# Resampling with its transposes inside a convolution, and the next batch's projections inside the closing products: a four-layer convolution chain on one Trainium2 core

## The chip, the core and the metric

The kernel runs on one NeuronCore of one Trainium2 chip. Five engines work beside each other: TensorE (PE, matrix products into the eight PSUM banks), VectorE (DVE), ScalarE (ACT), GpSimd (POOL) and SyncE (SP, which here only starts transfers). Each has its own instruction stream, and they meet only at semaphores. The metric is the device time of one launch in microseconds, the median of several runs.

## The reference, cut to what matters

The input is a batch of 8 images, 128 channels of 64 x 64 pixels (4096 pixels), in float32. Every image goes through four layers, independently of the other images:

```
layer 0: theta, phi, g = w_theta x, w_phi x, w_g x         # 64 x 4096 each
         x = x + w_last (softmax(theta^T phi) g)           # attention over 4096 pixels
layer 1: 3x3 convolution (dilation 3), 2D FFT, channel attention and a gate,
         inverse FFTs; x = x + concat(|out|, |gate|)
layer 2: y = conv3x3(x, padding 2) + b_conv + bias         # "conv2", 66 x 66
         y = upsample by 2 along H, then along W (12 taps each)
         y = leaky_relu(y, 0.2) * sqrt(2)
         x = downsample by 2 along H, then along W (12 taps each)   # 64 x 64
layer 3: q, k, v = qkv_w x; k, v = layer norm over 16 channels
         o = q (k^T v / 4096);   u = gelu(o1_w (o + x))
         out = gelu(o2_w u + x)
```

The up- and downsampling is separable, so it can be taken along either axis first.

## The kernel before

All 8 images run through one loop body, a hardware loop of 8 passes on each engine. Every engine's order is written out by hand, and each handover is a semaphore (`wait_ge`, `then_inc`). One pass has these stages on PE:

- **`prep`**: eight blocks of 512 pixels. Per block, theta (L301) and phi (L308), one float32 product of 512 columns each, then g (L318, four products of 64 columns). ACT copies each result out of PSUM rounded (L758, L760, L762), and DVE subtracts the rounded part to get the rest (L978, L983, L985). Between them PE already multiplies theta and phi for the row maxima of the softmax (`maxpass`, L330), and DVE takes the maxima (L994).
- **blocks**: the attention proper, some 340 us of a pass.
- **`conv1` to `inverse`**: layer 1.
- **`conv2`** (L532): 11 rounds of 6 output rows; 27 products of 396 columns each into one of two banks; ACT adds the bias and moves each round to `Xc` (L883).
- **`rows_first`** (L544): when all 11 rounds are there, 17 groups of up to 4 PE transposes turn the image so that rows are on the partitions. Each group is copied by ACT rounded (`XhH`, L889) and DVE keeps the rest (`XhL`, L1152). A group takes one pixel column of `Xc`, every 66th element. The last 10 upsampled rows don't fit the 128 partitions: DVE makes them with 36 multiply-adds (`Xcr`, L1142 and L1144, in three parts while conv2 runs), and 10 more transposes turn them (L552, `XrH` and `XrL`).
- **`past`**: these last rows in 11 groups of 12 channels: three products (`up`, L562 to L564), a leaky ReLU on ACT and DVE (L894, L1165), and the way down (`down`, L572); DVE keeps the result in `Zr` (L1157).
- **`resample`**: 64 groups of 2 channels. POOL gathers a group's pixels (`XgH`, `XgL`, L1392 and L1393), PE upsamples along both axes (L593 to L595, L603 to L605) and downsamples along the first (L613). Then `down_rows` (L643) downsamples along the second; ACT and DVE write the columns to `X` with a stride.
- **`keys_values`**: layer 3 up to one folded 128 x 128 matrix `GTm`.
- **`mlp`**: eight blocks of 512 pixels: first product (L710), GELU on ACT (L949, `uu`), second product (L703), DVE adds the image (L1249, `tt`), GELU on ACT (L943, `oo`). When block k of `tt` is there, SP starts the transfer that writes the output (L250) and the one that reads block k of the next image into `X` (L253).

Then every engine branches back to the loop's head (L731 on PE), where `prep` of the next image stands. `keep_warm` (L293) is a product whose result nobody reads. What orders the work around the change is thus the hand-written order, the two-bank alternations and the semaphores.

Of the kernel before, what the change touches and what calls it, by code (L numbers as in the profile page):

```python
# [7 lines left out]
CB = 64  # L8
BW = 512
# [15 lines left out]
XT = 20  # L25
FIR = 36
# [10 lines left out]
NR2 = HC // CROWS  # L37
HEADS, HD = 8, 16
# [3 lines left out]
ORDER = [0, 4, 1, 5, 2, 6, 3, 7]  # L42
# [7 lines left out]
START = 4  # L50


def chans(g):
    return min(RC, C - RC * g)

# [7 lines left out]
def build(nc, T, out):  # L63
# [3 lines left out]
    with ctx:  # L67
# [68 lines left out]
        PH2, at = place("PH2", pads_at, [128, HP2, HP2], f32r)  # L136
        PL2, _ = place("PL2", at, [128, HP2, HP2], f32r)
# [13 lines left out]
        absv, at = place("absv", at, [128, 2, BW])  # L151
        sqv, at = place("sqv", 0, [128, 2, BW])
# [12 lines left out]
        YtR, ax = place("YtR", ax, [RC * NR, 2, HU])  # L165
        XgH, at = place("XgH", at, [128, 2, 2, HC], f32r)
# [5 lines left out]
        Zr, at = place("Zr", at, [HK, 2, W - WR, C])  # L172
# [16 lines left out]
        psT = (bank[2], bank[3], bank[6], bank[7])  # L189
        psS, psA, psYH, psYL, psZ = bank[0:NS], bank[3:5], bank[5], bank[6], bank[7]  # L190
# [48 lines left out]
        def _(sp):  # L239
# [49 lines left out]
        def _(pe):  # L289
# [5 lines left out]
            def prep(b):  # L295
                for k in range(NB):
                    xk = X[:, k * BW:(k + 1) * BW]
                    pe.wait_ge(x_in[k], (b + 1) * 16)
                    if k >= 2:
                        pe.wait_ge(thL_done, b * NB + (k - 1))  # L300
                    pe.matmul(bank[k % 2][:, :], wth2[:, :], xk, start=True, stop=True).then_inc(th_ready, 1)  # L301
                    if k >= 1:
                        pe.wait_ge(phL_done, b * NB + k)
                        maxpass(b * NB, 0, 4 * k - 4)
                        maxpass(b * NB, 0, 4 * k - 3)
                    if k >= 2:
                        pe.wait_ge(phL_done, b * NB + (k - 1))
                    pe.matmul(bank[(2, 5)[k % 2]][:, :], wph2[:, :], xk, start=True, stop=True).then_inc(ph_ready, 1)  # L308
                    if k >= 1:
                        maxpass(b * NB, 0, 4 * k - 2)  # L310
                        maxpass(b * NB, 0, 4 * k - 1)
                    if k >= 2:
                        pe.wait_ge(g_done, b * NB + (k - 1))
                    else:

                        pe.wait_ge(t_done, b * NB + START)
                    for s in range(4):
                        last = pe.matmul(bank[6 + k % 2][:, s * CB:(s + 1) * CB], X[:, k * BW + s * 128:k * BW + (s + 1) * 128],  # L318
                                         wg[:, :], start=True, stop=True)
                    last.then_inc(g_ready, 1)  # L320
                pe.wait_ge(phL_done, (b + 1) * NB)
                for s in range(MC - 4, MC):
                    maxpass(b * NB, 0, s)
# [198 lines left out]
            def conv2(b):  # L522
                for r in range(NR2):
                    pe.wait_ge(p2H_done, b * NB + min((CROWS * r + CROWS - 1) // 8 + 1, NB))
                    pe.wait_ge(p2L_done, b * NB + min((CROWS * r + CROWS - 1) // 8 + 1, NB))
                    if r >= 2:
                        pe.wait_ge(c2_done, b * NR2 + (r - 1))
                    n = 0
                    for t in range(TAPS):
                        ky, kx = divmod(t, 3)  # L530
                        for wt, part in ((w3H, PH2), (w3H, PL2), (w3L, PH2)):
                            last = pe.matmul(bank[r % 2][:, 0:CROWS * HC], wt[:, t, :], part[:, CROWS * r + ky:CROWS * r + ky + CROWS, kx:kx + HC],  # L532
                                             start=n == 0, stop=n == 3 * TAPS - 1)
                            n += 1
                    last.then_inc(c2_ready, 1)


            def rows_first(b):
                pe.wait_ge(c2_done, (b + 1) * NR2)
                for q in range(17):  # L540
                    if q >= 4:
                        pe.wait_ge(xt_dve, b * XT + (q - 3))
                    for s in range(min(4, HC - 4 * q)):
                        last = pe.transpose(bank[2 + q % 4][0:HC, s * C:(s + 1) * C], Xc[:, 4 * q + s::HC], ident[:, :])  # L544
                    last.then_inc(xt_ready, 1)

                columns_ = Xcr[:, :, :, :].rearrange("p h m k -> p (h m k)")
                pe.wait_ge(fir_step, (b + 1) * FIR)
                for q in range(17, XT):
                    pe.wait_ge(xt_dve, b * XT + (q - 3))  # L550
                    for s in range(min(4, NR - 4 * (q - 17))):
                        last = pe.transpose(bank[2 + q % 4][0:HC, s * C:(s + 1) * C], columns_[:, 4 * (q - 17) + s::NR], ident[:, :])  # L552
# [3 lines left out]
            def past(b):  # L556
                def up(g):
# [3 lines left out]
                    ps = bank[g % 2][0:chans(g) * NR, 0:HU]  # L561
# [14 lines left out]
                pe.wait_ge(xt_dve, (b + 1) * XT)  # L576
                for g in range(NRG + 2):
# [897 lines left out]
```

## Time and profile before

| | us |
|---|---|
| median of 3 runs | 6200.29 (6199.23 to 6203.70) |
| the profiled execution's own time | 6204.04 |
| its span, first to last instruction | 6202.2 |
| PE busy in it | 5896.1 (95%) |
| DVE busy | 4304.6 (69%) |
| ACT busy | 3734.1 (60%) |
| POOL busy | 3030.4 (49%) |

One pass of the loop takes 771 us, and the passes look alike: prep of the fourth image begins at 2341.0 us, that of the fifth at 3114.3. The stage rows below are from that fourth pass and the turn to the fifth. A busy share is an average over stages; what bounds a stage is read from that stage. PEclk is the granted TensorE clock of a stretch, where 1.00 is 2.4 GHz and 0.50 is 1.2 GHz.

### The profile page before, as it was taken

How to read it: one execution, taken by the hardware profiler on the slowest of the kernel's cores; microseconds unless marked ns; L12 is line 12 of the kernel's file. 1: busy time of each engine (PE TensorE's matmuls, PEld its weight loads, DVE VectorE, ACT ScalarE, POOL GpSimd, SP SyncE). 2: the span in 40 equal slices, each digit the busy share in tenths (PEclk: the TensorE clock that was granted, in tenths of full speed). 3: DMA queues.
4: the chain of work that ended last, by engine and by line, in shares of the span. 5: the costliest groups of instructions: out<-in, count | busy, mean ns of one | idle time of the engine just before them, and what ended most of it. 6: DMA issues, size and time to landing. Idle time of an engine off the chain costs nothing.

```text
span 6202.2 us, 127119 instructions
## 1 busy us (share of the span) xinstructions
PE 5896.1 (95%) x37248; PEld 4628.8 (75%) x37248; DVE 4304.6 (69%) x8430; ACT 3734.1 (60%) x7131; POOL 3030.4 (49%) x3196
## 2 busy tenths in 40 slices
PE   7999999999999999999999999999999999999999
PEld 5777967779577786777867788677886778867788
DVE  7963689636896368964689546895468954689546
ACT  5864468644686446864468644686446864468644
POOL 5870358702586025860258602686126861268612
PEclk9999999999999999999999999999999999999999
DMA  0000000000000000000000000000000000000000
GB/s 29 1 1 1 1 28 1 1 1 1 28 1 1 1 1 28 1 1 1 3 26 1 1 1 10 19 1 1 1 16 13 1 1 1 18 12 1 1 1 14
DMA packets 22944, 42.51 MB, mean 7 GB/s; under 512 B 4004, under 2 KB 5742, under 8 KB 22382
## 3 DMA queue, kind: packets, MB, share of 16 engines
q1 hardware_dynamic: 22382, 35.76, 1.8%
q8 instruction: 262, 4.29, 0.3%
q14 instruction: 300, 2.46, 0.1%
HBM read 18.98 MB, written 16.78 MB: 6 GB/s over the span
## 4 chain that ended last, share of the span: by engine, by line
PE 82%; DVE 7%; issue 5%; ACT 5%; DMA 1%; SPq 0%; DVEq 0%; ACTq 0%; POOL 0%; POOLq 0%
PE bank L343 8%; PE bank L330 8%; PE bank L532 7%; PE bank L344 7%; PE bank L373 7%; PE bank L403 7%; PE bank L425 4%; PE bank L613 4%; PE bank L643 4%; DVE mx L994 2%; PE bank L593 2%; PE bank L603 2%; PE bank L293 1%; PE bank L654 1%; PE bank L437 1%
## 5 line engine op out<-in xcount | busy, mean ns | idle before, releaser
L1032 DVE TENSOR_TENSOR PL<-bank,PH 128x512 fp32r<-128x512 f32 x2048 | 1386.2, 680 | 100.6 <-ACT PH L795 99.7
L994 DVE TENSOR_REDUCE mx<-bank 128x1 f32<-128x512 f32 x2048 | 1378.2, 679 | 95.0 <-PE bank L330 94.5
L795 ACT ACTIVATE PH<-bank 128x512 fp32r<-128x512 f32 x2048 | 1224.1, 598 | 145.5 <-ACT bank L785 19.3
L785 ACT ACTIVATE bank<-bank 128x512 f32<-128x512 f32 x2048 | 1207.5, 590 | 151.2 <-PE bank L344 148.1
L1332 POOL TENSOR_TENSOR sumA<-sumA,PH 128x512 f32<-128x512 f32 x896 | 1174.3, 1311 | 117.4 <-ACT PH L795 112.4
L1332 POOL TENSOR_TENSOR sumB<-sumB,PH 128x512 f32<-128x512 f32 x768 | 995.7, 1297 | 32.5 <-ACT PH L795 32.5
L330 PE MATMUL bank<-PhS,ThH 128*128 128x512 f32 x2048 | 833.9, 414 | 56.3 <-DVE PhS L983 31.6
L343 PE MATMUL bank<-ThH,PhS 128*128 128x512 f32 x2048 | 836.6, 409 | 38.7 <-DVE PL L1032 36.5
L403 PE MATMUL bank<-PH,gA 128*128 128x512 f32 x2048 | 816.2, 399 | 1.3 <-ACT YH L778 1.3
L373 PE MATMUL bank<-PL,gA 128*65 128x512 f32 x2048 | 812.8, 397 | 1.7 <-DVE PL L1032 1.3
L344 PE MATMUL bank<-ThL,PhA 66*128 66x512 f32 x2048 | 813.7, 397 | 0.0
L330 PEld LDWEIGHTS bank<-PhS,ThH 128*128 128x128 f32 x2048 | 389.6, 191 | 358.4 <-issue 226.5
L343 PEld LDWEIGHTS bank<-ThH,PhS 128*128 128x128 f32 x2048 | 384.6, 188 | 238.2 <-DVE PL L1032 145.2
L1392 POOL CAST XgH<-XhH 66x132 fp32r x512 | 207.7, 406 | 551.7 <-PE bank L595 432.9
L403 PEld LDWEIGHTS bank<-PH,gA 128*128 128x128 f32 x2048 | 386.7, 189 | 108.2 <-issue 15.8
L344 PEld LDWEIGHTS bank<-ThL,PhA 66*128 66x128 f32 x2048 | 386.2, 189 | 61.4
L898 ACT ACTIVATE S1H<-bank 66x276 fp32r<-66x276 f32 x512 | 203.2, 397 | 294.2 <-PE bank L595 294.2
L373 PEld LDWEIGHTS bank<-PL,gA 128*65 128x65 f32 x2048 | 282.4, 138 | 101.1 <-DVE PL L1032 7.4
L613 PE MATMUL bank<-dnw_sb,Yt 128*69 128x64 f32 x4096 | 346.2, 228 | 7.0 <-DVE Yt L1176 7.0
L1378 POOL MEMSET XrH<- 64x1280 f32 x8 | 9.3, 1167 | 673.5 <-DVE X_sb L1125 673.5
L1341 POOL MEMSET PhA<- 2x4096 f32 x8 | 28.0, 3504 | 617.9 <-DVE tt L1249 616.4
L613 PEld LDWEIGHTS bank<-dnw_sb,Yt 128*69 128x69 f32 x4096 | 310.5, 142 | 20.5 <-DVE Yt L1176 9.9
(246 smaller groups left out, 11712.1 us busy)
## 6 DMA issues: line engine op xcount, KB each, us to landing
X_sb<-x SPq DMA_DIRECT2D x64, 256.0 KB, 3.8
out<-oo SPq DMA_DIRECT2D x64, 256.0 KB, 2.9
w<-w SPq DMA_DIRECT2D x1, 576.0 KB
w<-w SPq DMA_DIRECT2D x1, 288.0 KB
wkv<-wkv SPq DMA_DIRECT2D x1, 128.0 KB
dnm_sb<-dnm SPq DMA_DIRECT2D x1, 69.0 KB
wlastH_sb<-wlastH SPq DMA_DIRECT2D x1, 65.0 KB
ident_sb<-ident SPq DMA_DIRECT2D x1, 64.0 KB
```

The costliest lines, as they stand in the source:

```text
L330: pe.matmul(psA[s % 2][:, :], ThH[:, j * BW + t * 128:j * BW + (t + 1) * 128], PhS[:, k * BW:(k + 1) * BW], start=True, stop=True).then_in ...
L343: pe.matmul(psS[T % NS][:, :], PhS[:, i * 128:(i + 1) * 128], ThH[:, blk], start=True, stop=False)
L344: pe.matmul(psS[T % NS][:, :], PhA[:, i * 128:(i + 1) * 128], ThL[:, blk], start=False, stop=True).then_inc(s_ready, 1)
L373: pe.matmul(psYL[0:CB + 1, :], gA[:, i, 0:CB + 1], PL[:, T % NPL, :], start=i == 0, stop=i == MC - 1).then_inc(pvL_done, 1)
L403: pe.matmul(psYH[:, :], gA[:, i, 1:2 * CB + 1], PH[:, T % NPH, :], start=i == 0, stop=i == MC - 1).then_inc(pvH_done, 1)
L532: last = pe.matmul(bank[r % 2][:, 0:CROWS * HC], wt[:, t, :], part[:, CROWS * r + ky:CROWS * r + ky + CROWS, kx:kx + HC], start=n == 0, st ...
L613: last = pe.matmul(bank[6 + s][0:HK, (c * 2 + h) * W:(c * 2 + h + 1) * W], Yt[:, s, c * HU + h * HK:c * HU + (h + 1) * HK], dnw[:, :], sta ...
L785: act.activation(psS[T % NS][:, :], psS[T % NS][:, :], ACT.Exp).then_inc(exp_done, 1)
L795: act.activation(PH[:, T % NPH, :], psS[T % NS][:, :], ACT.Copy).then_inc(ph_done, 1)
L994: v.reduce_max(mx8[:, j % 2, t, k:k + 1], psA[s % 2][:, :], AX.X).then_inc(a_used, 1)
L1032: v.tensor_tensor(PL[:, T % NPL, :], psS[T % NS][:, :], PH[:, T % NPH, :].bitcast(f32), ALU.subtract).then_inc(pl_done, 1)
L1332: pool.tensor_tensor(to, of, PH[:, T % NPH, :].bitcast(f32), ALU.add).then_inc(sum_step, 1)
```

## The change

Three things change.

**Inside conv2.** `rows_first` and the loop of `past` are gone as stages. The image is turned by rows: each round of conv2 (6 image rows) gives two groups of three transposes (`turn`), whose operand is one contiguous row of `Xc`. Round e carries the two groups of round e-1, after its 9th and 18th product. The round with the last image rows is computed third (`CONV_ORDER`), so DVE makes the extra lines in 12 multiply-adds over all 66 columns after the fourth round; their 10 transposes (`turn_last`) stand behind the fifth round, and the 13 steps of `past` stand three to a round in the sixth to tenth. Only the last round's two groups, and six `keep_warm` products, stand behind conv2. `PH2`, `PL2` and `Zr` get other places in the memory, so that the new writes don't meet what conv2 reads; POOL's zeroing of `XgH` to `S1L` no longer waits for conv2. In layer 3 the evictions to `X` are contiguous, the order of blocks is plain, and a token product waits for one of the two evicting engines, no longer for both.

**Across the loop's end.** `mlp` of image b and `prep` of image b+1 become one function, `turnover`. Its step k holds theta, phi, g and maxima of block k of the new image, with the second product of block k+2 and the first product of block k+3 of the old image between them. Theta, phi, g and the second product have one PSUM bank each, where each had two. SP starts the read of a block of `X` ahead of the write of the output block. POOL zeroes the edges of `PH1`, `PL1` before the cast of block 7, no longer after block 3.

**The loop.** `turnover(-1)` (projections alone) stands ahead of the loop, the loop has 7 passes with `batch` and then `turnover`, and the last image's `batch` and `turnover` (closing products alone) stand behind it. The backward branch is now between the maxima and the attention blocks.

```diff
+CONV_ORDER = [0, 1, NR2 - 1, *range(2, NR2 - 1)]
+FIR_AT, XR_AT, PAST_AT = 3, 4, 5
...
+psTh, psPh, psG, psU, psO = bank[0], bank[2], bank[5], (bank[1], bank[7]), bank[6]
...
             def finish(b, more):
                 for k in range(NB):
+                    if more:
+                        sp.wait_ge(t_done, b * (MLP * NB) + (MLP * (k + 1) + START))
+                        sp.dma_start(X[:, ck], x_v[b + 1, :, ck]).then_inc(x_in[k], 16)
                     sp.wait_ge(o_done, b * NB + (k + 1) + START)
                     sp.dma_start(out_v[b, :, ck], oo[:, k % 2, :]).then_inc(out_sem[k % 2], 16)
-                    if more:
-                        sp.wait_ge(t_done, b * NB + (k + 1) + START)
-                        sp.dma_start(X[:, ck], x_v[b + 1, :, ck]).then_inc(x_in[k], 16)
...
+            def turnover(b, old, new):
...
+                def theta(k):
+                    pe.wait_ge(x_in[k], (n + 1) * 16)
...
+                def second(k):
+                    pe.wait_ge(u_done, b * (MLP * NB) + MLP * (k + 1))
+                    if k >= 1:
+                        pe.wait_ge(t_done, b * (MLP * NB) + (MLP * k + START))
...
+                if old:
+                    keep_warm(bank[2], 2)
+                    pe.wait_ge(gt_done, b + 1)
+                    first(0)
+                    first(1)
+                    second(0)
+                    first(2)
+                    second(1)
+                for k in range(NB):
+                    if new:
+                        theta(k)
+                    if old and k + 2 < NB:
+                        second(k + 2)
+                    if new and k >= 1:
+                        pe.wait_ge(phL_done, b * (LOW * NB) + LOW * (NB + k))
+                        maxpass(n * NB, 0, 4 * k - 4)
+                        maxpass(n * NB, 0, 4 * k - 3)
+                    if new:
+                        phi(k)
+                    if old and k + 3 < NB:
+                        first(k + 3)
+                    if new and k >= 1:
+                        maxpass(n * NB, 0, 4 * k - 2)
+                        maxpass(n * NB, 0, 4 * k - 1)
+                    if new:
+                        gee(k)
...
             def conv2(b):
-                for r in range(NR2):
+                for e, r in enumerate(CONV_ORDER):
...
+                        if t == TAPS - 1:
+                            last.then_inc(c2_ready, 1)
+                            if e == XR_AT:
+                                turn_last(b)
+                        if t % 3 == 2:
+                            if e >= 1 and t < TAPS - 1:
+                                turn(b, e - 1, t // 3)
+                            past(b, past_round(e, t // 3))
+                turn(b, NR2 - 1, 0)
+                turn(b, NR2 - 1, 1)
+                keep_warm(bank[0], 6)
...
+            def turn(b, e, half):
+                q = turned(e, half)
+                pe.wait_ge(c2_done, b * NR2 + (e + 1))
+                if e >= 1:
+                    pe.wait_ge(xt_dve, b * XT + (turned(e - 1, half) + 1))
+                for s in range(TG3):
+                    row = conv_rows(e, half) + s
+                    last = pe.transpose(bank[2 + half][0:HC, s * C:(s + 1) * C], Xc[:, row * HC:(row + 1) * HC], ident[:, :])
+                last.then_inc(xt_ready, 1)
...
+                def second(k):
+                    v.wait_ge(o2_ready, b * NB + (k + 1))
+                    v.wait_ge(o_done, b * NB + max(k - 1, 0) + START)
+                    v.tensor_tensor(tt[:, k % 2, :], psO[:, :], X[:, columns(k)], ALU.add).then_inc(t_done, MLP)
...
-            with pe.Fori(0, B) as b:
-                prep(b)
+            turnover(-1, False, True)
+            plain(pe)
+            with pe.Fori(0, B - 1) as b:
+                batch(b)
+                turnover(b, True, True)
+                plain(pe)
+            batch(B - 1)
+            turnover(B - 1, True, False)
```

Three places of PE's order. First the end of conv2 in the kernel before: the round's last products, then the transposes of the whole image.

```order
L532 MATMUL bank<-PH_66,w3H_sb 128x396
L532 MATMUL bank<-PL_67,w3H_sb 128x396
L532 MATMUL bank<-PH_66,w3L_sb 128x396
L539 REGISTER_ALU
L544 MATMUL bank<-ident_sb,Xc 66x128 x16
L542 ISA
L544 MATMUL bank<-ident_sb,Xc 66x128 x4
```

The same stage now, a third of a later round (`L584` is conv2's product, `L607` a row transpose, `L628` to `L630` `up`, `L638` `down`):

```order
L584 MATMUL bank<-PH_78,w3H_sb 128x396
L584 MATMUL bank<-PL_79,w3H_sb 128x396
L584 MATMUL bank<-PH_78,w3L_sb 128x396
L604 REGISTER_ALU
L607 MATMUL bank<-ident_sb,Xc 66x128 x3
L625 REGISTER_ALU
L628 MATMUL bank<-upH_sb,XrH 80x138
L629 MATMUL bank<-upL_sb,XrH 80x138
L630 MATMUL bank<-upH_sb,XrL 80x138
L638 MATMUL bank<-dnr_sb,YtR 69x60 x2
```

Transposes and `past` have moved between conv2's products. Next, one step of the projections before (`L301` theta, `L330` maxima, `L308` phi, `L318` g):

```order
L301 MATMUL bank<-X_sb,wth_sb 128x512
L303 REGISTER_ALU
L328 REGISTER_ALU
L330 MATMUL bank<-PhS,ThH 128x512
L328 REGISTER_ALU
L330 MATMUL bank<-PhS,ThH 128x512
L308 MATMUL bank<-X_sb,wph_sb 128x512
```

The same step now (`L320` theta, `L344` the second product, `L382` maxima, `L325` phi, `L338` the first product, `L331` g):

```order
L320 MATMUL bank<-X_sb,wth_sb 128x512
L341 REGISTER_ALU
L343 REGISTER_ALU
L344 MATMUL bank<-uu,o2t_sb 128x512
L380 REGISTER_ALU
L382 MATMUL bank<-PhS,ThH 128x512
L380 REGISTER_ALU
L382 MATMUL bank<-PhS,ThH 128x512
L325 MATMUL bank<-X_sb,wph_sb 128x512
L338 MATMUL bank<-X_sb,GTm_sb 128x512
```

One product of the old image stands behind theta and one behind phi. Last, where PE's backward branch stands, before:

```order
L703 MATMUL bank<-uu,o2t_sb 128x512 x2
L731 REGISTER_ALU
L731 COMPARE_AND_BRANCH
```

and now (`L311` is `keep_warm`, `L389` the row of maxima that the first scores need):

```order
L382 MATMUL bank<-PhS,ThH 128x512
L796 REGISTER_ALU
L796 COMPARE_AND_BRANCH
L311 MATMUL bank<-w3H_sb 128x512 x6
L389 MATMUL bank<-ident_sb,mxHL 2x128 x4
```

The branch has moved from between two images' work to between the last maxima and the first scores of the same image.

## Rows read from the trace of the kernel before

**Rows 1.** The page's head: busy time of each engine, share of the span, instructions.

```profile
PE 5896.1 (95%) x37248; PEld 4628.8 (75%) x37248; DVE 4304.6 (69%) x8430; ACT 3734.1 (60%) x7131; POOL 3030.4 (49%) x3196
```

**Rows 2.** The chain that ended last, shares of the span by engine.

```profile
PE 82%; DVE 7%; issue 5%; ACT 5%; DMA 1%; SPq 0%; DVEq 0%; ACTq 0%; POOL 0%; POOLq 0%
```

**Rows 3.** Stretches: length, busy PE, PEld, DVE, ACT, POOL (instructions), PEclk, DMA share, GB/s.

```profile
2848.00:2903.00 55.00, 55.00 (x297) 54.95 (x297) 9.85 (x31) 8.54 (x15) 2.28 (x2) 1.00 0.00 1
2903.00:2917.00 14.00, 11.56 (x78) 8.00 (x77) 12.49 (x30) 11.20 (x20) 1.66 (x4) 1.00 0.00 1
2917.00:2933.80 16.80, 14.00 (x82) 13.15 (x82) 7.96 (x25) 4.39 (x13) 1.44 (x4) 0.54 0.00 1
...
3029.00:3094.30 65.30, 60.35 (x481) 55.47 (x479) 30.80 (x76) 15.21 (x37) 0.00 (x0) 1.00 0.00 1
...
3114.30:3120.00 5.70, 5.66 (x13) 3.46 (x14) 1.38 (x2) 2.72 (x4) 0.76 (x2) 0.53 0.35 115
3120.00:3153.00 33.00, 28.51 (x114) 15.99 (x112) 29.97 (x51) 11.20 (x22) 6.00 (x15) 1.00 0.00 1
```

**Rows 4.** Timeline behind conv2: start, us, engine, line, what, count, [idle before, releaser].

```profile
2903.00 0.34 PE L532 MATMUL bank<-PH,w3L_sb 128*128 128x396 f32 x1
2903.38 0.59 ACT L883 ACTIVATE Xc<-bank,b_sb 128x396 f32<-128x396 f32 x1 [4.43 <-PE bank L532]
...
2904.03 1.97 PE L544 MATMUL bank<-ident_sb,Xc 128*66 128x128 f32 x16 [0.68 <-ACT Xc L883]
...
2906.62 9.97 DVE L1152 TENSOR_TENSOR XhL<-bank,XhH 66x512 fp32r<-66x512 f32 x17
...
2916.93 2.52 DVE L1152 TENSOR_TENSOR XrL<-bank,XrH 66x512 fp32r<-66x512 f32 x3 [0.34 <-ACT XrH L889]
...
2919.96 0.40 POOL L1392 CAST XgH<-XhH 66x132 fp32r x1 [14.83 <-DVE XrL L1152]
...
2921.09 0.47 PE L562 MATMUL bank<-upH_sb,XrH 128*120 128x138 f32 x1
...
2921.76 0.65 PE L572 MATMUL bank<-dnr_sb,YtR 120*69 120x60 f32 x4
...
2922.18 0.45 PE L562 MATMUL bank<-upH_sb,XrH 128*120 128x138 f32 x1
...
2933.80 0.32 PE L593 MATMUL bank<-upH_sb,XgH 128*66 128x138 f32 x1
```

**Rows 5.** Timeline of DVE in conv2: end of layer 1's image; multiply-adds over 36 rows.

```profile
2851.09 1.37 DVE L1120 TENSOR_TENSOR PL<-X_sb,PH 128x512 fp32r<-128x512 f32 x2
...
2879.41 2.71 DVE L1142 SCALAR_TENSOR_TENSOR Xcr<-Xc,upf_sb,Xcr 128x180 f32<-128x180 f32 x10
```

**Rows 6.** Timeline from the first closing product to the next image's first maxima.

```profile
3094.55 1.98 PE L710 MATMUL bank<-X_sb,GTm_sb 128*128 128x512 f32 x4
...
3097.53 0.69 DVE L1249 TENSOR_TENSOR tt<-bank,X_sb 128x512 f32<-128x512 f32 x1 [3.03 <-PE bank L703]
...
3114.34 2.07 PE L301 MATMUL bank<-X_sb,wth_sb 128*128 128x512 f32 x2 [4.52 <-issue]
...
3120.12 1.02 PE L330 MATMUL bank<-PhS,ThH 128*128 128x512 f32 x2
```

**Rows 7.** The page's transfers: KB each, median us from issue to landing.

```profile
X_sb<-x SPq DMA_DIRECT2D x64, 256.0 KB, 3.8
```

**Rows 8.** Theta products on PE: idle time ahead of them (us, times).

```profile
  issue: 23.2, 7
```

**Rows 9.** Timeline of the last projection steps.

```profile
3132.41 0.94 POOL L1313 MEMSET PH<- 128x210 f32 x4
...
3145.44 1.00 PE L318 MATMUL bank<-wg_sb,X_sb 128*128 128x64 f32 x8
...
3147.72 0.71 PE L330 MATMUL bank<-PhS,ThH 128*128 128x512 f32 x2 [0.38 <-DVE PhS L983]
...
3154.78 2.68 PE L293 MATMUL bank<-w3H_sb 128*128 128x512 f32 x6
```

More of the change, by code:

```diff
@@ L326, in maxpass @@
+                if new:
+                    pe.wait_ge(phL_done, b * (LOW * NB) + LOW * 2 * NB)
+                    for s in range(MC - 4, MC):
+                        maxpass(n * NB, 0, s)
             def maxpass(g, j, s):
@@ new lines, in turn_last, with past, up @@
+            def turn_last(b):
+                rows_ = Xcr[:, :, :, :].rearrange("p w m k -> p (w m k)")
+                pe.wait_ge(fir_step, (b + 1) * FIR)
+                for k in range(XR):
+                    for s in range(min(4, NR - 4 * k)):
+                        last = pe.transpose(bank[4 + k][0:HC, s * C:(s + 1) * C], rows_[:, 4 * k + s::NR], ident[:, :])
+                    last.then_inc(xt_ready, 1)
+            def past(b, g):
+                def up():
+                    if g == 0:
+                        pe.wait_ge(xt_dve, b * XT + (2 * XR_AT + XR))
@@ L890, in layer2, with turn @@
-                for g in range(NRG):
-                    act.wait_ge(r1_ready, b * NRG + (g + 1))
-                    if g >= 2:
-                        act.wait_ge(ry_done, b * NRG + (g - 1))
-                    act.activation(RlR[0:chans(g) * NR, g % 2, :], bank[g % 2][0:chans(g) * NR, 0:HU], ACT.Relu, scale=0.8 * GAIN).then_inc(rr_done, 1)
+                def turn(e, half):
+                    q, r = turned(e, half), conv_rows(e, half)
+                    act.wait_ge(xt_ready, b * XT + (q + 1))
+                    act.activation(XhH[:, r:r + TG3, :], bank[2 + half][0:HC, 0:TG3 * C].rearrange("p (w c) -> p w c", w=TG3), ACT.Copy).then_inc(xt_act, 1)
@@ new lines, in layer2 @@
+                for e, r in enumerate(CONV_ORDER):
+                    for third in range(3):
+                        if third == 2:
+                            act.wait_ge(c2_ready, b * NR2 + (e + 1))
+                            act.activation(Xc[:, r * CROWS * HC:(r + 1) * CROWS * HC], bank[e % 2][:, 0:CROWS * HC], ACT.Identity, bias=b3[:, 2:3]).then_inc(c2_done, 1)
+                            if e == XR_AT:
+                                turn_last()
+                        elif e >= 1:
+                            turn(e - 1, third)
+                        past(past_round(e, third))
@@ L1167, in layer2 @@
                     if g >= 2:
                         kept(g - 2)
-                kept(NRG - 2)
-                kept(NRG - 1)
+                for e in range(NR2):
+                    for third in range(3):
+                        if e == XR_AT and third == 2:
+                            turn_last()
+                        if e >= 1 and third < 2:
+                            turn(e - 1, third)
+                        past(past_round(e, third))
+                    if e == FIR_AT:
+                        last_rows()
```

342 lines of the change are left out of this document (177 added, 165 removed).

## The prediction, made before the changed kernel ran

> **What bounds the kernel now.** I read the page's head first: PE is busy 95% of the span [rows 1]. The chain of waits comes next, and PE holds 82% of it [rows 2]. So the question is where PE isn't doing needed work, and the stretches answer it [rows 3]. In conv2 PE is busy all 55.0 us while DVE and ACT have work for under 10 us each. Behind conv2 stand 30.8 us, from the start of its last product at 2903.00 to the first product of the resampling at 2933.80 [rows 4]: 14 us of transposes, paced by DVE, which is busy 12.5 of them, and 16.8 us of the last rows at a granted clock of 0.54 [rows 3]. The second such place is the loop's end: closing products, a gap of 4.5 us, then projections that start at clock 0.53 and settle to steps in which DVE is busy 30.0 of 33 us [rows 3, 6]. The change works on both.
>
> **First part: conv2.** It takes away those 30.8 us per image and gives back four things.
>
> - Transposes inside conv2: 20 groups of 3, and 10 more, make 70. Sixteen in a run took 1.97 us, 0.12 each [rows 4]: 8.4 us.
> - The last rows, 11 groups: one full round of up and down took 1.09 us (2921.09 to 2922.18) at the half clock [rows 3, 4]. Among conv2's products, which ran at 1.00 [rows 3], I take 0.55, so 6.0 us.
> - One stall: the first `up` waits until DVE has the 10 extra transposes. From the end of the fifth round ACT needs 0.38 + 0.59 for its `Xc` copy [rows 4], 0.8 for the first extra copy, then DVE three of 0.84 (2.52 us in all [rows 4]), some 4 us. PE has the 10 transposes, nine products of 0.185 (297 in 55.0 us [rows 3]) and one group in between, 3.2 us. Stall: 0.7 us.
> - The tail behind the last product: 0.38 to ACT, 0.59 for `Xc` [rows 4], 0.6 for three transposes, 0.46 for ACT's first copy, 0.46 + 0.46 for its second and DVE's rest of it (a 512-wide one is 9.97 / 17 = 0.59 us [rows 4], a group has 384), 0.5 for POOL to start (2919.45 to 2919.96) and 0.8 for its two gathers [rows 4], 0.3 to PE: 4.6 us. POOL no longer has the second channel pair ready by then: another 0.8 us.
>
> Sum: 30.8 - 8.4 - 6.0 - 0.7 - 4.6 - 0.8 = 10.3 us per image, 82 us for eight.
>
> The trace has no transpose between other products, so bounds: below, the inserted work is free, as when weights load beside products (gain 24.7 us); above, each piece costs its full duration because its wait drains the pipeline: 70 x 0.27 (the end of one transposes run lies that far behind its last start), 33 x 0.40 and 11 x 0.65 [rows 4] make 39 us, a loss of 15. I take the spacing, since the 16 transposes in a run already change their weights each time.
>
> Costed at nothing: DVE's twelve wider multiply-adds. Ten over 36 rows took 2.71 us [rows 5], so 66 columns at most 6 us; they stand between rounds four and five, where DVE has over 40 us free [rows 3]. Without that cover the first `up` waits, up to 6 us per image. The round of the last rows moved to third place needs all of layer 1's image; DVE has written its last part at 2852.5 [rows 5], the third round begins two rounds of 5.0 us after 2848.0. The contiguous evictions and the single wait in layer 3 also gain nothing: PE is busy 60.4 of 65.3 us there [rows 3], and its remaining waits are for DVE's normalisation.
>
> **Second part: the loop's end.** Count from the first closing product, 3094.55.
>
> - Lead. The first maxima started at 3120.12, 25.6 later [rows 6]. Now SP reads block 0 once DVE has its `tt`, 3097.53 + 0.69 [rows 6]; a read lands 3.8 us after issue [rows 7], so theta can start at 3102.1. Then theta, the second product, phi, the first product, theta and the second product again at 0.86 each (two in 1.98 us less the last one's tail [rows 6]) and g at 0.83 to 1.00 [rows 9]: 3108.1. Gain 12.0.
> - Steps. Before, six steps from 3120.12 to 3147.72, 4.6 each, DVE at 91% [rows 3, 6, 9]. A step gets one `tt` more on DVE, 0.69, so 5.3; PE's own sum per step is 4 x 0.86 + g 0.9 + 4 maxima products of 0.23, 5.3 too. Five steps of 5.3 and one of 4.6 are 31.1, against 27.6. Loss 3.5.
> - The branch. PE stood 23.2 us on seven occasions ahead of theta, waiting for nothing the trace shows [rows 8], 3.3 each; blocks of `X` had landed long before. I take it as the cost of going back to the loop's head. It now falls between the last maxima products and `keep_warm`, whose six products took 2.68 us and already ended after DVE's maxima [rows 9]. So 3.3 us are on the path again, on six turns; the last image falls through.
> - The clock. PE idles 3 us before theta (the second product of block 1 waits for `tt` at 3098.2 and ends at 3099.2). Before, 4.5 us of idleness were followed by 5.7 us at 0.53 [rows 3, 6], which cost 2.4. I count half, 1.2, and 0.5 for a colder start behind the branch.
>
> Six turns: 12.0 - 3.5 - 3.3 - 1.7 = 3.5 each, 21 us. The last turn has no branch: 7 us. The closing products of the last image stand alone, and the second product now has one bank: PE 1.16 + DVE 0.69 + a handover make 2.0 per block, where two products of 0.86 took 1.7; 2 us lost. Sum: 26 us. Bounds: if the steps run at PE's and DVE's sums laid end to end (8 us), all is lost and 7 us more per turn; if clock and branch cost nothing, 8.5 per turn, 58 us.
>
> Other moves: the output write now stands behind the read of `X` on SP, 0.35 us of issue. POOL's zeroing, 1.8 us (from 3132.41 [rows 9]), now delays the cast of block 7; it lies beside DVE's last maxima, and uncovered it would cost 1.8 us on seven turns.
>
> The trace shows only that PE stood. The Trainium skill (Runtime: NRT & Kernel Launch, Instruction fetch mechanics) says that a taken branch to a place outside the prefetched window must first fetch it; by that the 3.3 us move with the branch. If the idle time had another cause, it would stay away, and the sum would be 20 us better. The trace agrees in that there are seven such waits for eight images, and the first image is entered without a backward branch.
>
> **Total.** The profiled execution's own time is 6204.0, 3.7 above the median. 6204.0 - 82 - 26 = 6096; on the median's scale 6092.
>
> **Rivals.**
>
> 1. The turn gives all back: PE and DVE, both at 5.3 of 5.3 us, get in each other's way. For it: single banks and one order on both. Against: in 3120 to 3153 they already share 33 us at 28.5 and 30.0 [rows 3]. Time 6092 + 26 = 6118.
> 2. Weaving costs more: small waits in conv2 halve that gain. For: 22 groups each wait for ACT and DVE. Against: these two have 2.5 us of work in a round of 5. Time 6092 + 41 = 6133.
> 3. Better: neither branch nor cold clock costs anything at the turn, or the woven pieces hide in part. Time 6092 - 26 = 6066.
> 4. Slower: conv2's stream is broken at each insertion, so that the pieces cost their durations, 39 us, instead of 14.4. Price 25 us per image, 200 in all: 6290. It decides from 28 us per image on, twice my term. For it: each piece carries a wait. Against: the run of transposes and the rounds of up and down keep their spacing across waits [rows 4].
> 5. Slower: the clock in conv2. Transposes now stand between all its products; at the half clock conv2's 55 us double, 440 us in all: 6530; from a quarter of that on nothing is left. Rows speak against it: the stretch of transposes alone was granted 1.00 [rows 3]. The Trainium skill (TensorE: Matmul & The Clock Gate, Part 4: PE-mode transpose) says that the full clock doesn't engage for transposes; the measurement differs and decides.
>
> **How the numbers follow.** Forecast 0.52, rival 1 0.17, rival 2 0.13, rival 3 0.13, rivals 4 and 5 together 0.05. The first reaches some 15 us to both sides. The range goes from 6056, below rival 3, to 6144, above rival 2; what is left out is the slower pair and the ends of the others. About 0.2% (12 us) is what a measurement can tell from no change; faster needs a time under 6188. All but the slower pair and the worst of rival 2 are there: faster 0.93, same 0.02, slower 0.05.
>
> **What would show it.** Conv2 from first to last product near 70 us at clock 1.00; some 5 us from its last product to the first of the resampling; theta about 8 us behind the first closing product; steps of 5.3 us; a PE gap near 3 us behind the last maxima. A gap inside conv2 that ends with DVE or ACT would speak for rival 2, steps of 6 or more for rival 1, a clock under 0.9 in conv2 for rival 5. The forecast is wrong if conv2 takes over 80 us or the turn isn't shorter.

## The result, and the profile after

The changed kernel took 6128.39 us (median of 4 runs, 6126.83 to 6131.4) beside 6200.88 in the same runs for the kernel before: ratio 0.9884, 95% interval 0.9872 to 0.9896. Forecast were 6092 us, 108 saved; measured, 72.5 saved. The profiled execution has a span of 6125.0 us, 77.2 under that of before.

First the page's head after, and the shares of the chain by engine, to be held against [rows 1, 2]:

```profile
PE 5827.3 (95%) x37264; PEld 4548.4 (74%) x37264; DVE 4280.8 (70%) x8278; ACT 3742.6 (61%) x7171; POOL 3033.4 (50%) x3196
...
PE 86%; ACT 5%; DVE 4%; issue 4%; DMA 0%; SPq 0%; DVEq 0%; ACTq 0%; POOL 0%; POOLq 0%
```

PE is as full as before. Where the time went shows only by stages. The turn is the stretch from the first closing product of one image to the first scores of the next. The stretches of the fourth image, in the columns of [rows 3]: conv2, its tail, the resampling, layer 3 up to the first closing product, the turn, the turn's steps, and two pieces behind the turn's last maxima:

```profile
2822.50:2892.90 70.40, 69.20 (x445) 67.30 (x444) 28.07 (x64) 22.79 (x49) 3.80 (x6) 1.00 0.00 1
2892.90:2897.60 4.70, 2.75 (x15) 1.81 (x13) 1.02 (x2) 1.46 (x3) 0.82 (x3) 1.00 0.00 0
2897.60:2998.30 100.70, 99.18 (x1093) 89.22 (x1094) 75.34 (x193) 51.04 (x128) 48.08 (x126) 1.00 0.00 0
2998.30:3062.72 64.42, 58.89 (x482) 51.63 (x480) 30.75 (x76) 13.95 (x36) 0.00 (x0) 1.00 0.01 1
3062.72:3124.40 61.68, 50.97 (x177) 28.03 (x177) 39.23 (x68) 24.88 (x43) 10.30 (x18) 0.92 0.21 70
3076.95:3108.06 31.11, 29.45 (x115) 17.10 (x113) 27.95 (x47) 14.82 (x28) 5.28 (x14) 1.00 0.28 94
...
3114.00:3118.90 4.90, 1.32 (x3) 0.51 (x3) 1.99 (x5) 1.17 (x1) 0.00 (x0) 0.50 0.03 7
3118.90:3124.40 5.50, 5.50 (x16) 3.21 (x17) 0.21 (x2) 0.59 (x1) 0.00 (x0) 0.52 0.02 4
```

Added over all images, from the starts of PE's products in the two timelines (before less after, us):

| stage | before | after | saved | forecast |
|---|---|---|---|---|
| conv2 and up to the resampling, 8 | 685.1 | 601.2 | 84.0 | 82 |
| resampling, 8 | 763.6 | 796.6 | -32.9 | 0 |
| layer 3 up to the first closing product, 8 | 524.1 | 515.6 | 8.4 | 0 |
| turn, 7 | 452.5 | 431.7 | 20.8 | 28 |
| last closing products | 14.6 | 21.9 | -7.3 | -2 |
| scores to conv2, 8, head and end | | | 4.3 | 0 |

The row that decides is the second: the resampling, whose products, shapes and counts are the same, takes 100.2 to 101.7 us where it took 95.2 to 95.9, in seven images. In the eighth it takes 92.8. Seven run in the batch loop's code; the last image has a copy of its own.

The turn after, on PE and, in one row, DVE (start, us, engine, line, what, count, [idle before, releaser]; compare [rows 6]):

```profile
3062.72 1.98 PE L338 MATMUL bank<-X_sb,GTm_sb 128*128 128x512 f32 x4
...
3071.20 1.12 PE L320 MATMUL bank<-X_sb,wth_sb 128*128 128x512 f32 x2 [2.14 <-DMA X_sb<-x]
...
3076.95 1.02 PE L382 MATMUL bank<-PhS,ThH 128*128 128x512 f32 x2
...
3113.95 1.36 PE L382 MATMUL bank<-PhS,ThH 128*128 128x512 f32 x2 [0.65 <-DVE mx L1111]
3118.59 0.20 DVE L1116 TENSOR_REDUCE bank<-mx 128x4 f32<-128x32 f32 x1 [2.55 <-issue]
3118.89 2.90 PE L311 MATMUL bank<-w3H_sb 128*128 128x512 f32 x6 [3.58 <-issue]
3121.72 1.86 PE L389 MATMUL bank<-ident_sb,mxHL 128*2 128x128 f32 x8
...
3124.40 0.42 PE L395 MATMUL bank<-ThH,PhS 128*128 128x512 f32 x1
```

The first maxima start 14.2 us behind the first closing product, where it was 25.6; then come five steps of 5.3 us and one of 4.6; then PE and DVE both stand, waiting for nothing that the trace shows, and PE runs on at half the clock.

### The profile page after: what moved, and what is told of

The parts are those of the page before. It is cut to its first block, busy times and chain, and to the rows that moved or that the text cites. A ratio compares the mean times of both kernels' runs of the same rounds, so it can differ in the third digit from the quotient of the medians.

```text
span 6125.0 us, 126537 instructions
## 1 busy us (share of the span) xinstructions
PE 5827.3 (95%) x37264; PEld 4548.4 (74%) x37264; DVE 4280.8 (70%) x8278; ACT 3742.6 (61%) x7171; POOL 3033.4 (50%) x3196
## 4 chain that ended last, share of the span: by engine, by line
PE 86%; ACT 5%; DVE 4%; issue 4%; DMA 0%; SPq 0%; DVEq 0%; ACTq 0%; POOL 0%; POOLq 0%
PE bank L382 8%; PE bank L395 8%; PE bank L584 7%; PE bank L396 7%; PE bank L455 7%; PE bank L425 7%; PE bank L676 5%; PE bank L477 5%; PE bank L707 4%; PE bank L656 2%; PE bank L666 2%; PE bank L658 1%; PE bank L497 1%; PE bank L311 1%; PE bank L552 1%
## 5 line engine op out<-in xcount | busy, mean ns | idle before, releaser
L382 PE MATMUL bank<-PhS,ThH 128*128 128x512 f32 x2048 | 841.3, 420 | 42.5 <-DVE PhS L1074 20.1
L382 PEld LDWEIGHTS bank<-PhS,ThH 128*128 128x128 f32 x2048 | 390.1, 191 | 322.6 <-issue 189.6
L676 PE MATMUL bank<-dnw_sb,Yt 128*69 128x64 f32 x4096 | 350.7, 229 | 7.0 <-DVE Yt L1313 7.0
L676 PEld LDWEIGHTS bank<-dnw_sb,Yt 128*69 128x69 f32 x4096 | 310.8, 142 | 35.9 <-DVE Yt L1313 5.7
L1322 DVE TENSOR_TENSOR S1L<-bank,S1H 66x276 fp32r<-66x276 f32 x512 | 223.8, 437 | 124.0 <-ACT S1H L1002 123.5
```

Source lines behind the costliest of these rows:

```text
L382: pe.matmul(psA[s % 2][:, :], ThH[:, j * BW + t * 128:j * BW + (t + 1) * 128], PhS[:, k * BW:(k + 1) * BW], start=True, stop=True).then_in ...
L676: last = pe.matmul(bank[6 + s][0:HK, (c * 2 + h) * W:(c * 2 + h + 1) * W], Yt[:, s, c * HU + h * HK:c * HU + (h + 1) * HK], dnw[:, :], sta ...
```

## Experiments

What was in question: why the resampling got slower (32.9 us, which no step of the prediction had), and whether the two gains come from what they were put down to. A "pair" below is one iteration of the resampling's loop (two groups of channels), from the starts of the 64 first up-column products of an image, last less first, times 2/63: 2.86 to 2.88 us before, 3.03 to 3.07 after in seven images, 2.79 in the last. Three theories: A, the changed starting value of the semaphores alters the registers that the loop's waits compare with; B, the place of the loop's code in PE's program; C, the tiles' new places in memory, or the exchanged axes. That the last image, with the same tiles and the same products, is the fastest spoke against C from the start.

**Starting value back to 4.**

```
-START = 40
+START, START_T = 4, 40          # 40 for t_done alone
```

> The changed kernel, with the starting value of the `started` semaphores back at 4 (only t_done keeps 40). In the order of PE's instructions the resampling's loop then has the rows of the kernel before again: one register operation before its down products less, one more before the next up products. Theory A (the raised starting value makes the loop slower through the registers of its waits): a pair of channel groups goes from 3.03 us (seven images of the changed kernel) to 2.87, so 31 x 0.16 = 5 us in each of seven images, 35 us: 6093. Theory B (where the loop's code lies among PE's instructions: the last image of the changed kernel has a copy of the loop with the same rows and takes 2.79): the code moves by one or two rows, so the time may change either way, but the kernel before with the same raised values does not follow it. Theory C (new memory places or exchanged axes): a pair stays at 3.03 and the kernel at 6128.

Measured 6125.56 us, ratio 0.9888 (0.9872 to 0.9905); a pair 3.02 to 3.07 in seven images, 2.78 in the last. Theory A falls.

**Starting value raised in the kernel before.**

```
+START_R = 40                    # s1_done, y_done, z_done, s3_ready, s1_ready
-pe.wait_ge(s1_done, G - 1 + START)
+pe.wait_ge(s1_done, G - 1 + START_R)
```

> The kernel before, with the starting value of the five semaphores of the resampling's loop raised from 4 to 40; nothing else. The loop then has the changed kernel's rows. Theory A: a pair goes from 2.87 to 3.03 us, 31 x 0.16 x 8 = 40 us more: 6241. Theory B: no rule for it; the loop's head stands one row earlier. Theory C: no change, 6200.

Measured 6199.14 us, ratio 1.0003 (0.9993 to 1.0012), a pair 2.85 to 2.87. The loop had the changed kernel's waits and kept its time: A falls from this side too.

**Code moved by empty instructions.**

```
+for _ in range(32): plain(pe)   # ahead of conv2's last fillers
```

> The changed kernel, with 32 empty instructions on PE ahead of the filler products that follow conv2's last transposes, where PE waits; the loop's rows stay and its code moves by 32 places. Theory A and theory C: a pair stays at 3.03 us; the time at 6128, and up to 1 us per image more if the empty instructions are not covered. Theory B: the pair's time moves, down to 2.79 (7 x 31 x 0.24 = 52 us less, 6076) or up.

Measured 6130.58 us, ratio 0.9893 (0.9877 to 0.9910). Nothing follows for the theories: the execution has as many instructions as the changed kernel's (126537), and PE's built program is as long (15795 entries), so the empty ones are not in the program and no code moved. It is a second measurement of the changed kernel.

**Code moved by three and by eight small products.**

```
+for _ in range(3):              # or 8
+    pe.matmul(bank[0][:, 0:C], w3H[:, 0, :], w3H[:, 0, :], start=True, stop=True)
 keep_warm(bank[0], 6)
```

> The changed kernel with three products of 128 columns more on PE ahead of the fillers behind conv2's last transposes. There PE waits 1.24 us for POOL after the fillers, so the three cost under 0.2 us. The resampling's loop keeps its rows, but its code moves on by three places (from place 3197 of PE's program to 3200 in the batch loop, from 6462 to 6468 in the last image). In every kernel with raised or lowered starting values so far the batch loop's copy stood at 3197, and took 3.02 to 3.07 us a pair; the kernel before has it at 3189, with 2.86; the last image's copy is at 6462, with 2.79. Theory B (the place of the code): a pair changes by over 0.05 us in at least one of the two copies, and the late products behind the loop's branch (0.14 and 0.12 us spacing where others have 0.07) move or go. Down to 2.79 means 6128 - 52 = 6076. Theory C (memory places, exchanged axes, the batch as a register): a pair stays at 3.03 in seven images and 2.79 in the last, 6128.

> The same with eight such products, 0.5 us, still covered: the loop's copies move to 3205 and 6478. Theory B: again another time per pair than 3.03 and 2.79 in at least one copy, not necessarily that of three products. Theory C: no change, 6128.

Measured 6100.16 us, ratio 0.9844 (0.9827 to 0.9860), and 6101.92, ratio 0.9847 (0.9831 to 0.9864): more work, 28 and 26 us less time. A pair takes 2.89 to 2.90 in both, 2.75 in the last image. Here is the place in the loop, PE's timeline of the changed kernel first, around the branch back (it lies between the down products, L676, and the next up products, L656):

```profile
2926.39 0.29 PE L668 MATMUL bank<-S1H,upL_sb 128*128 128x276 f32 x1
2926.59 0.71 PE L676 MATMUL bank<-dnw_sb,Yt 128*69 128x64 f32 x8
2927.29 0.27 PE L656 MATMUL bank<-upH_sb,XgH 128*66 128x138 f32 x1
2927.40 0.23 PE L657 MATMUL bank<-upL_sb,XgH 128*66 128x138 f32 x1
2927.53 0.28 PE L658 MATMUL bank<-upH_sb,XgL 128*66 128x138 f32 x1
2927.65 0.23 PE L656 MATMUL bank<-upH_sb,XgH 128*66 128x138 f32 x1
2927.72 0.23 PE L657 MATMUL bank<-upL_sb,XgH 128*66 128x138 f32 x1
```

and the same stretch with three products more (lines two further on):

```profile
2939.26 0.29 PE L670 MATMUL bank<-S1H,upL_sb 128*128 128x276 f32 x1
2939.45 0.71 PE L678 MATMUL bank<-dnw_sb,Yt 128*69 128x64 f32 x8
2940.11 0.28 PE L658 MATMUL bank<-upH_sb,XgH 128*66 128x138 f32 x1
2940.22 0.23 PE L659 MATMUL bank<-upL_sb,XgH 128*66 128x138 f32 x1
2940.29 0.23 PE L660 MATMUL bank<-upH_sb,XgL 128*66 128x138 f32 x1
2940.35 0.23 PE L658 MATMUL bank<-upH_sb,XgH 128*66 128x138 f32 x1
```

Read the differences of the starts. In the changed kernel the third and fourth product behind the branch come 0.13 and 0.12 us after the one before; moved, 0.07 and 0.06, as everywhere else. These products wait for no semaphore. A and C have no answer to that; theory B stands. The resampling as a whole went from 796.6 to 763.4 us, what the kernel before takes; 28 of these 33 us reach the total, since the turns and layer 3 were 7.8 us longer in that execution.

**The kernel before, moved to the bad place.** First eight products, which bring the loop to the changed kernel's place if entries of the program are simply counted:

```
+for _ in range(8):              # then 5
+    pe.matmul(bank[2][:, 0:C], w3H[:, 0, :], w3H[:, 0, :], start=True, stop=True)
 keep_warm(bank[2], 4)           # ahead of the resampling
```

> The kernel before with eight products of 128 columns more on PE ahead of the fillers in front of the resampling. Its loop, with no other edit, moves from place 3189 to 3197, where the changed kernel has it. The products themselves cost at most 1 us per image (up to 0.1 each at the low clock there), 8 us. Theory B (the place of the code): a pair of channel groups goes from 2.86 to 3.03 us, 31 x 0.17 x 8 = 42: 6245 to 6250. Theory C: a pair stays at 2.86, 6200 to 6208.

Measured 6206.61 us, ratio 1.0015 (1.0005 to 1.0024). The products cost more than forecast, 14 us, and a pair takes 2.82 to 2.84, no slower, which gives 11 back. B as put there failed, but the count was wrong: the trace has two products with a load of weights each for every product in plain float32 (L676 of the changed kernel, 512 in an image for 256) and one for every product in the rounded format (`fp32r`, here the fast format). Counted by that, an estimate, five products are needed.

> The kernel before with five such products instead of eight. In the program, a product of the fast format becomes two entries (weights, product) and one of the plain format four; counted so, an estimate, the loop's first entry stands at 6846 in the changed kernel (3.03 us a pair), at 6836 in the kernel before (2.86), at 6852 with three products more in the changed kernel (2.89) and with eight more in the kernel before (2.83), at 6862 with eight more in the changed kernel (2.89). Five products put the kernel before at 6846. Theory B as a matter of the place alone: a pair goes to 3.0 us and shows the late products behind the branch (0.14 and 0.12 us), 31 x 0.17 x 8 = 42 and about 12 for the five products, as the eight had: 6250. Rival (the bad place is one of the whole program, or depends on what else the changed kernel has): 2.83 to 2.87, 6200 to 6212.

Measured 6236.95 us, ratio 1.0063 (1.0046 to 1.0080): 30 us more than with eight. A pair takes 2.96 to 2.97, and PE's timeline shows the same two late products:

```profile
3005.12 0.28 PE L607 MATMUL bank<-S1H,upL_sb 128*128 128x276 f32 x1
3005.24 0.69 PE L615 MATMUL bank<-dnw_sb,Yt 128*69 128x64 f32 x8
3005.91 0.28 PE L595 MATMUL bank<-upH_sb,XgH 128*66 128x138 f32 x1
3006.03 0.23 PE L596 MATMUL bank<-upL_sb,XgH 128*66 128x138 f32 x1
3006.16 0.28 PE L597 MATMUL bank<-upH_sb,XgL 128*66 128x138 f32 x1
3006.28 0.23 PE L595 MATMUL bank<-upH_sb,XgH 128*66 128x138 f32 x1
3006.35 0.23 PE L596 MATMUL bank<-upL_sb,XgH 128*66 128x138 f32 x1
```

So the place by itself makes the loop slow, in either kernel. By place (estimated entry at the loop's head) a pair takes: 6836, before, 2.86; 6846, before moved, 2.96, changed 3.03; 6852, before moved 2.83, changed moved 2.89; 6862, changed moved, 2.89. In the built programs the loop is entered at 6839, 6849, 6855 and 6865: three more each, so the differences hold, and the two slow kernels have it at the same entry. The kernel with starting value 4 and the next two below have it at 6849, too (3.02 to 3.08 a pair in seven images), the kernel before with raised values at 6839 (2.85 to 2.87).

What remains at equal places, 0.06 us, is not the place. In the changed kernel it sits at the down products ahead of the branch, 0.18 to 0.19 us behind the last up product where others have 0.13, in seven images; with the rotated loop (below) still in the seven that run in ACT's batch loop, and not in the last, which has ACT's own copy but PE's and DVE's loop code. So it goes with ACT's copy, or with what else sets the last image apart; why wasn't tried.

**Without the weaving at the turn.**

```
-turnover(b, True, True)
+turnover(b, True, False)
+turnover(b, False, True)        # on PE, ACT and DVE
```

> The changed kernel without the weaving: at each turn all closing products of one image, then all projections of the next, both with the single banks. The last image's closing products alone stepped at 2.72 us a block and took 22.1 us from the first product to the last; the first image's projections alone stepped at 4.41. So a turn: 22 to theta, 4 to the first maxima, 6 x 4.4 to the last step, 16.3 from there to the next scores, 69 us, against 61.7 to 63.2: 6 to 7 more on seven turns, 6128 + 45 = 6173. Rival (the weaving itself gains only what the prediction's net of 3.5 us per turn was): 6152. Either way the resampling is untouched, unless its code's place matters (theory B), in which case a pair's time moves here too.

Measured 6183.13 us, ratio 0.9977 (0.9967 to 0.9986), 10 more than forecast; the rival's 6152 is out. A turn takes 69.3 to 69.8 us (66.1 the last), theta 22.1 behind the first closing product, as these two rows of PE's timeline show:

```profile
2313.66 1.98 PE L338 MATMUL bank<-X_sb,GTm_sb 128*128 128x512 f32 x4
...
2335.76 1.02 PE L320 MATMUL bank<-X_sb,wth_sb 128*128 128x512 f32 x2
```

On the mean a turn takes 69.0 us unwoven, 61.7 woven and 64.6 in the kernel before. Weaving is worth 7.4 us per turn against this kernel and 3.0 against the kernel before: 4.4 of the 7.4 pay for what else the change does at the turn (single banks, the branch behind the maxima and the clock there), which no run takes apart. The resampling, at the same place, was 4.5 us longer in this execution.

**Transposes and last rows behind conv2.**

```
-    if t % 3 == 2: turn(b, e - 1, t // 3); past(...)   # between conv2's products
+for e in range(NR2): ... turn(...); past(...)          # behind them, same order
```

> The changed kernel with the exchanged axes, but all transposes and all groups of the last rows behind conv2's products, in the order they had, on PE, ACT and DVE (DVE's multiply-adds for the last rows ahead of them). The loop's code stays at 3197. Conv2's products then take 55.0 us again. If weaving is what gains: PE's 15.4 us stand alone and DVE's 23 remainders pace them (20 of 0.46 and 3 of 0.84, 11.7 us, with handovers between three engines), some 19 us, and then the tail of 4.7: 79 us against 75.1, and up to 6 more if the clock drops: 6128 + 8 x 4 = 6160, up to 6210. Rival (the exchanged axes and the new order of transposes and last rows bring the gain by themselves): 76 us and less than 10 us in all, under 6138.

Measured 6196.43 us, ratio 0.9998 (0.9989 to 1.0008). The stretches of two images, conv2 and what stands behind it:

```profile
2074.20:2129.20 55.00, 55.00 (x297) 54.93 (x297) 9.93 (x19) 8.56 (x15) 3.80 (x6) 1.00 0.00 1
2129.20:2156.30 27.10, 19.01 (x162) 14.64 (x160) 18.57 (x47) 15.64 (x37) 0.86 (x3) 1.00 0.00 1
2843.75:2898.80 55.05, 55.05 (x299) 54.98 (x297) 9.92 (x19) 8.58 (x15) 3.80 (x6) 1.00 0.00 1
2898.80:2929.30 30.50, 22.77 (x162) 18.23 (x162) 19.01 (x47) 16.03 (x37) 0.93 (x3) 0.83 0.00 1
```

From conv2's first product to the resampling that is 82.1 us in four images at the full clock, and 84.8 to 86.0 in the four where the clock fell (0.83 over the last row), against 75.1 woven and 85.6 before. The total is in the forecast range, the rival (under 6138) is out. The exchanged axes and the new order alone bring up to 4 us per image; the weaving brings 7 to 11.

**The batch loop cut elsewhere.**

```
-with pe.Fori(0, B - 1) as b: batch(b); turnover(b, True, True)
+batch(0); turnover(0, True, True, lead=True)
+with pe.Fori(0, B - 1) as b:                       # and so on DVE
+    turnover(b, True, True); batch(b + 1); turnover(b + 1, True, True, lead=True)
```

> The changed kernel with the batch loops of PE and DVE cut at another point: ahead of the first theta product, where PE waits 2.1 us for the transfer of X, instead of behind the last maxima. Theory (the 3.6 us that PE stands and the 2.55 that DVE stands behind the last maxima are the cost of going back): from the last maxima products' step to the next scores 11.8 us become the 6.95 of the first image; theta starts 1.5 us later (3.6 less 2.1). Net 3.3 on six turns, 4.9 on the seventh, 25 us: 6103. Rival (what stands there is a wait that the profile doesn't show, so it stays): 6128. The resampling's copies move to 2865 (first image) and 6407 (the others); by theory B a pair's time may change with it, and this is to be taken from the stages, not the total.

Measured 6087.52 us, ratio 0.9821 (0.9804 to 0.9837). PE's idle time ahead of the fillers behind the last maxima, in the changed kernel (us, times):

```profile
L311 PE MATMUL bank<-w3H_sb x304: 387/397/767, 67.0 to 6098.8; 128*128 128x512 f32 x152
its engine sat idle before it (us, times) until:
  issue: 20.1, 6
```

With the loop cut ahead of theta this entry is gone, and the wait there for `X` has grown from 14.1 us in seven turns to 18.0:

```profile
L320 PE MATMUL bank<-X_sb,wth_sb x128: 592/648/1222, 26.3 to 5353.7; 128*128 128x512 f32 x128
its engine sat idle before it (us, times) until:
  DVE wkvc_sb L1426: 26.3, 1
  DMA X_sb<-x: 18.0, 7
```

The idle time moved with the branch and hides in another wait. The turns add up to 413.9 us, 17.8 less, not the forecast 25: theta's first products now run at 0.72 of the clock (6 us) where they ran at 1.00, as this stretch of the fourth turn shows (columns of [rows 3]):

```profile
3044.00:3050.00 6.00, 5.98 (x16) 2.96 (x16) 2.07 (x3) 1.69 (x3) 0.60 (x1) 0.72 0.24 85
```

Of the 41 us less in the total the larger part is not the branch's: the resampling, its code moved too, gives 29.3 us. Layer 3 takes back 5.4, the scores up to conv2 4.7.

**The resampling's loop written out on PE**, and the same with fewer register operations:

```
-with pe.Fori(0, NGR // 2 - 1) as j:
+for j in range(NGR // 2 - 1):
...
+FROM_XG, FROM_S1, FROM_Y, FROM_Z = 2, 4, 5, 7      # second kernel only
```

> The kernel with the rotated batch loop (6087.5), and PE's loop over the pairs of channel groups written out 31 times in the program instead of branching back. Theory B (what the loop loses lies at its branch: behind it 0.66 us from the first down product to the next up product, where the other half of the pair has 0.46, and late products if the place is bad): a pair goes from 2.90 to about 2.70, 31 x 0.2 x 8 = 50 us less: 6040. Rival 1 (the chain through ACT and DVE sets the pair, 1.45 us from the last up product of a half to the next half's down products): a pair stays near 2.85, 6075. Rival 2 (4 times 1150 more places in PE's program cost fetches): slower than 6087.

> The same with the starting values of the five semaphores of the resampling shifted so that PE's waits of one half share two values (POOL then counts one step per channel group): in the batch loop's copy 67 register operations in place of 92 and no separate instruction for adding where there were 37. If registers cost nothing, as the kernel before with raised values had it (6199), the time is that of the kernel written out, 6040. Rival (an instruction of the sequencer costs time on PE even where nothing branches): 0.02 to 0.05 us for each of 62 instructions, 7 images, 9 to 22 us less.

Measured 6048.84 us, ratio 0.9757 (0.9741 to 0.9774), and 6051.6, ratio 0.9763 (0.9746 to 0.9779). A pair takes 2.73 to 2.79 (2.67 and 2.70 in the last image), where rival 1 had 2.85 and the forecast 2.70. Behind the place where the branch was, the next up product comes 0.52 us behind the first down product instead of 0.66, as in the first kernel's timeline:

```profile
2880.00 0.71 PE L678 MATMUL bank<-dnw_sb,Yt 128*69 128x64 f32 x8
2880.52 0.26 PE L658 MATMUL bank<-upH_sb,XgH 128*66 128x138 f32 x1
```

The register operations cost nothing that shows. Both kernels beat the changed kernel and the kernel before.

## Why the prediction was right in sign and short by 36 us

- Conv2. Right, step by step: 70.6 us from first to last product (70.1 from the terms 55.0, 8.4, 6.0, 0.7), clock 1.00, 4.6 us to the resampling (forecast 4.6, and 0.8 behind it for the second channel pair, of which 0.3 shows), 84 us in all for 82. PE's one long wait in conv2, for `XrL`, took 1.2 us where 0.7 were forecast; what is left for the pieces, 70.6 - 55.0 - 1.2, is 14.4, the forecast 8.4 and 6.0. So they cost their spacing and not their durations; rivals 2, 4 and 5 fall with it. Against rival 5 the prediction also had the 14 us of transposes at 1.00 in the kernel before. That row bears less than was put on it: the clock fell to 0.50 right behind that stretch (2918.3), and with the transposes behind conv2 it fell among them and the last rows in four of eight images. What decides is the 1.00 over conv2's 70.4 us, with 70 transposes among 297 products.
- "Sum: ... 82 us for eight" took the stages in between as unchanged. This is the failed step: the resampling had no term. PE's code in front of its loop changed, the loop came to a place where two products behind each branch come late, 31 times per image. The resampling lost 32.9 us; moving the code gave it 33 back, and the kernel 28. The 0.06 us per pair in seven images, 13 us, are still in the moved kernel and not settled; the last image's faster copy and the new place's own gain make up for them. The scores, also without a term, gave 5.0.
- Layer 3 was put at nothing, since its remaining waits are for DVE. It gave 8.4 us: in the fourth image these waits stayed (5.0 us before, 5.5 after), but PE is busy 16.9 us with the token products where it was 18.7. Which of the two edits there did it wasn't tried.
- Lead: 11.3 us gained (25.6 to 14.2), forecast 12.0. Steps: 31.1 us, exactly the forecast 31.1.
- Branch: forecast 3.3 us on six turns between the last maxima and the fillers; the trace has 20.1 us on six, 3.35 each, and DVE stands 2.55 beside it. The Trainium skill (Runtime: NRT & Kernel Launch, Instruction fetch mechanics) says that a taken branch out of the fetched window waits for a fetch; the trace agrees in that the wait stands where the branch is put, in both kernels. That it is a fetch no run here shows.
- Clock: the term was put ahead of theta, where it stayed at 1.00; it fell behind the branch instead, to 0.50 and 0.52 for 10 us. From the last step's first maxima product (3108.06) to the next scores it took 16.3 us, 4.9 more than before (11.5), where 3.8 were forecast.
- Last closing products: 2 us lost, forecast; 7.3 measured. The term "2.0 per block" was mis-sized, and its reason wrong. PE's timeline of the last image:

```profile
6109.05 1.12 PE L344 MATMUL bank<-uu,o2t_sb 128*128 128x512 f32 x2 [0.74 <-ACT uu L825]
6110.01 1.02 PE L338 MATMUL bank<-X_sb,GTm_sb 128*128 128x512 f32 x2
6111.77 1.12 PE L344 MATMUL bank<-uu,o2t_sb 128*128 128x512 f32 x2 [0.74 <-ACT uu L825]
```

  A block takes 2.72 us, and the second product waits for ACT, not for the bank: the first product now stands directly ahead of the second that needs it. So 0.96 us from a second product to the next first, and 1.76 from there through the first product, ACT's Gelu (0.60) and two handovers to its second product, come one behind the other. In the turn the projections fill that gap.
- Sum of the turn and the end: 13.4 us for 26. Rival 1 (all given back) did not come, half of it did.
- That 6128 lies inside the stated range is luck in part: the range reached so far up for rivals 1 and 2, and what filled most of the distance was a stage that neither names.

## What to carry to other kernels

A loop that an engine's sequencer (the part that hands it its instructions) runs many times can take another time when code ahead of it changes: compare its iteration time before and after, image by image, even where the loop itself is untouched, and try it with a few instructions more in front, or written out. Work that was woven into a stretch bound by PE cost its spacing here, not its duration, transposes too. Put the branch of an outer loop where its engine waits for a transfer anyway, and look at what one image without the branch takes: the difference is the branch's price.

## What the runs showed that was not expected

- The place of a loop's code on PE changed an iteration by 0.10 to 0.14 us of 2.9: the kernel before went from 2.86 to 2.83 and 2.96 by eight or five small products in front. Which places are bad the runs don't tell, beyond the one that two kernels share.
- Three products more made a kernel 28 us faster.
- The branch back inside the loop, with the register operations there, costs 0.14 us in the rotated kernel (0.66 to 0.52 written out). The Trainium skill (Advanced Engine Details and Errata, Control Flow Timing) gives about 0.11 us for a compare-and-branch; the trace is near it. But the 0.66 is no constant: it is 0.70 in the changed kernel's batch loop and 0.58 in its last image's copy, so by place the branch costs some 0.06 to 0.18.
- An empty instruction need not be in the program: with 32 more of them PE's built program kept its length.
- Starting values of semaphores change the registers that waits use, and that moved no time (6199.14 beside 6199.86).
